# A fused attention and mixture-of-experts block: ScalarE and VectorE in another order, twelve front rows, eight gate products a tile

**Profiler page.** The page is one execution under the profiler, slowest core; times in us unless marked ns, Lnnn a source line. Parts: engine busy times, 40 slices in busy tenths (PEclk is TensorE's granted clock), DMA queues, the critical chain, the costliest instruction groups (busy, mean ns, idle before and its releaser), DMA issues.

```text
span 1020.5 us, 22864 instructions
## 1 busy us (share of the span) xinstructions
PE 940.0 (92%) x8250; PEld 619.0 (61%) x8250; DVE 585.0 (57%) x1071; ACT 520.7 (51%) x931; POOL 485.2 (48%) x413
## 2 busy tenths in 40 slices
PE   4979999999999768999979999999999999999994
PEld 3435555555556445666757776767666666767672
DVE  5879898989877765775545543333333333333332
ACT  4667888888888765634434532323232332323230
POOL 6467777777776553257845103323232323323232
PEclk9989999999999998999989999999999999999998
DMA  9688998899986446479998657667666666666653
GB/s 318 194 237 226 278 284 198 260 271 295 267 248 167 124 135 197 156 259 349 373 380 268 232 127 108 105 106 100 114 97 107 102 100 107 104 107 103 110 77 50
DMA packets 233008, 189.85 MB, mean 186 GB/s; under 512 B 169795, under 2 KB 170310, under 8 KB 232774
## 3 DMA queue, kind: packets, MB, share of 16 engines
q1 hardware_dynamic: 213424, 144.56, 51.2%
q0 software_dynamic: 17792, 42.74, 22.0%
q10 hardware_dynamic: 1686, 1.09, 0.4%
HBM read 61.30 MB, written 91.40 MB: 150 GB/s over the span
## 4 chain that ended last, share of the span: by engine, by line
PE 64%; DVE 12%; ACT 9%; DMA 8%; issue 3%; POOL 2%; SPq 1%; DVEq 0%; ACTq 0%; POOLq 0%
PE psum L457 56%; DMA arena<-in_ffn_w 4%; ACT arena L768 3%; PE psum L449 3%; PE psum L1441 2%; PE psum L1599 1%; DMA arena<-in_wqT 1%; DVE arena L1180 1%; ACT arena L790 1%; DMA out<-arena 1%; PE psum L1444 1%; DVE small L1183 1%; DVE arena L1371 1%; ACT arena L648 1%; DVE psum L1193 1%
## 5 line engine op out<-in xcount | busy, mean ns | idle before, releaser
L457 PE MATMUL psum<-arena 128*128 128x256 f16 (+3 forms) x5496 | 764.8, 300 | 20.0 <-ACT arena L740 11.0
L457 PEld LDWEIGHTS psum<-arena 128*128 128x128 f16 (+1 forms) x5496 | 473.2, 98 | 281.9 <-issue 15.9
L1013 POOL DMA_INDIRECT out<-arena x78 | 121.0, 1551 | 323.5 <-DVE arena L1427 323.2
L862 ACT ACTIVATE arena<-arena 128x512 f32 x78 | 56.2, 722 | 172.0 <-DVE arena L1427 172.0
L1409 DVE CAST arena<-arena 128x512 f16<-128x512 f32 x78 | 33.3, 427 | 163.2 <-ACT arena L847 163.2
L847 ACT ACTIVATE arena<-psum,small 128x256 f32<-128x256 f32 x156 | 65.4, 470 | 114.3 <-PE psum L457 114.3
L1427 DVE SCALAR_TENSOR_TENSOR arena<-psum,arena 128x512 f32<-128x512 f32 x78 | 58.6, 751 | 95.6 <-PE psum L457 93.8
L449 PE MATMUL psum<-small,arena 128*128 128x128 f16 x1104 | 78.2, 219 | 5.4 <-POOL arena L881 2.3
L886 POOL TENSOR_TENSOR arena<-arena 128x1024 f16<-128x1024 f32 x32 | 68.0, 2126 | 25.9 <-ACT arena L667 25.9
L992 POOL DMA_INDIRECT sorted_rows<-arena x64 | 66.0, 1031 | 18.6 <-issue 9.7
L449 PEld LDWEIGHTS psum<-small,arena 128*128 128x128 f16 x1104 | 63.9, 98 | 17.2 <-issue 9.1
(11 more groups left out here) (156 smaller groups left out, 985.5 us busy)
## 6 DMA issues: line engine op xcount, KB each, us to landing
sorted_rows<-arena SPq DMA_DIRECT2D x26, 804.0 KB, 5.3
arena<-in_ffn_w SPq DMA_DIRECT2D x72, 256.0 KB, 4.1
xrows<-arena SPq DMA_DIRECT2D x32, 512.0 KB, 3.0
arena<-in_x SPq DMA_DIRECT2D x56, 256.0 KB, 4.3
arena<-xrows SPq DMA_DIRECT2D x32, 256.0 KB, 6.2
out<-arena SPq DMA_DIRECT2D x32, 256.0 KB, 5.2
x_parts<-arena SPq DMA_DIRECT2D x24, 256.0 KB, 3.3
arena<-xrows POOLq DMA_DIRECT2D x18, 256.0 KB, 6.5
```

The source lines that it names most:

```text
L457: last = eng.matmul(dst, lhs(a, k), rhs(c, k), start=(n == 0), stop=(n == 3 * KB - 1))
L862: act.activation(wbias[:, u, :], downb[:, bass.ds(place, 1), :].rearrange("p o n -> p (o n)"), ACT.Copy, scale=slot_meta[:, n % NMETA, u, ...
L1013: pool.indirect_dma_start(out=out[:, :], out_offset=bass.IndirectOffsetOnAxis(ap=slot_meta[:, n % NMETA, u, 0:1].bitcast(U32), axis=0), in ...
```

**Starting point.**

| | us |
|---|---|
| median of three runs | 1022.38 |
| lowest, highest | 1021.37, 1025.39 |
| the profiled execution, its own time | 1022.18 |
| its span | 1020.5 |
| TensorE matmul busy | 940.0 (92%) |
| VectorE, ScalarE, GpSimd busy | 585.0, 520.7, 485.2 |

**Task.**

```python
def block(x, ctx, tau, delta, ...):          # x (4, 1024, 512), ctx (4, 64, 512), 16 heads of 32
    q, k, v = heads(layernorm(x) @ Wq.T + bq), heads(ctx @ Wk.T + bk), heads(ctx @ Wv.T + bv)
    p = softmax((q @ k.T * tau + delta) / sqrt(32))
    x = x + merge(p @ v) @ Wo.T + bo
    h = layernorm(x)
    scores = softmax(h @ gate_w.T)           # 8 experts, the best 2 of each row
    w, i = top_k(scores, 2); w = w / (w.sum() + 1e-20)
    routed = sum over the 2 of w * (silu(h @ up_w[i] + up_b[i]) @ down_w[i] + down_b[i])
    return x + routed + silu(h @ sh_up_w + sh_up_b) @ sh_down_w + sh_down_b
```

**Modification.** In the attention loop ScalarE casts the tile's weights ahead of the query output and no longer after the output transposes; the guess of the first layernorm comes earlier, since VectorE makes the moments one tile ahead. The casts of tiles 10 and 11 move from the loop's first tile to its second. In the last six tiles the probabilities are turned, copied and multiplied in two halves, high then low. On the sync queue the values are placed batch by batch, the stores of the first tiles come ahead of some loads, and 4 zero fills lie ahead of the loop instead of 8. Twelve rows, not eight, have a buffer of their own ahead of the scatter; the four new ones lie over the last expert's weights, whose cast waits for their scatter. The gate's 12 products a tile become 8: the high part of the rows is multiplied by both parts of the gate side by side (16 columns), the low part by the high part of the gate, and one addition in the routing sums the two halves. Some semaphores are merged.

```diff
@@ -39,7 +39,7 @@
 RBUF = ROW + TOPK
-RING, FRONT = 6, 8
+RING, FRONT = 6, 12
 FILLS = 13
@@ -129,6 +129,8 @@
 zero_row = att(ROW)
+logit_parts = att(TILES * 2 * E).rearrange("p (t h e) -> p t h e", t=TILES, h=2)
+assert cuts["att"] <= (PLACES - 2) * PLACE_W
 cuts["att"] = (PLACES - 2) * PLACE_W
@@ -176,7 +178,7 @@
 FIRST = TB + 1
-FIRST_FILLS, SECOND_FILLS = 8, 11
+FIRST_FILLS, SECOND_FILLS = 4, 12
 LAST_Q = TILES - KB - 3
@@ -270,7 +277,7 @@
 att_o = att_ps[:, :, 0:2 * DK].rearrange("p r (j n) -> p r j n", j=2)
-gate_ps = psum[:, 4, VW:VW + E]
+gate_ps = psum[:, 4, VW:VW + 2 * E].rearrange("p (h e) -> p h e", h=2)
 turn_ps = psum[:, 6, :]
@@ -497,27 +510,25 @@
                 sp.dma_start(kblk[r, h, :, :, j * SK:(j + 1) * SK], k_parts[r, h]).then_inc(kblk_ready, 16)
-        def place_values(u):
-            sp.wait_ge(v_split, u + 1)
-            for b in range(2 * u, 2 * u + 2):
-                src = slice(b % 2 * SK, (b % 2 + 1) * SK)
-                for j in range(2):
-                    r, c = slice(j * SK, (j + 1) * SK), slice(j * DK, (j + 1) * DK)
-                    for h in range(2):
-                        sp.dma_start(vblk[r, h, b, :, c], v_parts[src, h, u, :, c]).then_inc(vblk_ready, 16)
-
-        for f in range(FIRST_FILLS // 2):
+        def place_values(b):
+            sp.wait_ge(v_split, b // 2 + 1)
+            src = slice(b % 2 * SK, (b % 2 + 1) * SK)
+            for j in range(2):
+                r, c = slice(j * SK, (j + 1) * SK), slice(j * DK, (j + 1) * DK)
+                for h in range(2):
+                    sp.dma_start(vblk[r, h, b, :, c], v_parts[src, h, b // 2, :, c]).then_inc(vblk_ready, 16)
+
+        for f in range(FIRST_FILLS):
             fill(f)
...
         place_values(0)
-        for f in range(FIRST_FILLS // 2, FIRST_FILLS):
-            fill(f)
+        sp.wait_ge(xlo_done, TB + 1)
+        store_x(sp, TB)
         sp.wait_ge(ln1_done, TB + 2)
         sp.dma_start(xin[:, 1, :], x[TB + 3]).then_inc(xin_loaded[1], 16)
-        for m in range(TB, TB + 2):
-            sp.wait_ge(xlo_done, m + 1)
-            store_x(sp, m)
+        sp.wait_ge(xlo_done, TB + 2)
+        store_x(sp, TB + 1)
         for m in range(TB, TB + 2):
@@ -531,7 +542,7 @@
                 load_pair(sp, 0)
-            if m < TILES:
+            if 1 <= n and m < TILES:
                 sp.wait_ge(xlo_done, m + 1)
@@ -540,7 +551,12 @@
                              ).then_inc(wstage_loaded[(n + 1) % 2], 16)
-            if m + 2 < TILES:
+            if n == 0:
+                sp.wait_ge(ln1_done, m + 1)
+                sp.dma_start(xin[:, m % 2, :], x[m + 2]).then_inc(xin_loaded[m % 2], 16)
+                sp.wait_ge(xlo_done, m + 1)
+                store_x(sp, m)
+            if 1 <= n and m + 2 < TILES:
                 sp.wait_ge(ln1_done, m + 1)
@@ -556,16 +572,15 @@
             if n == TILES - 1:
-                sp.wait_ge(filled, 16 * 2 * FILLS)
-                sp.wait_ge(trash_zeroed, 32)
+                sp.wait_ge(zeroed, 16 * (2 * FILLS + 2))
                 for k in range(2):
...
                 load_pair(sp, 2)
-            if n == 1:
-                place_values(1)
-            if 2 <= n < 2 + FILLS - FIRST_FILLS:
-                fill(FIRST_FILLS + n - 2)
+            if 1 <= n < B:
+                place_values(n)
+            if 1 <= n < 1 + FILLS - FIRST_FILLS:
+                fill(FIRST_FILLS + n - 1)
             elif SECOND_FILLS <= n < SECOND_FILLS + FILLS:
@@ -577,6 +592,8 @@
                     sp.wait_ge(xrow_stored[k], 16 * (m // 2 + 1))
+                if m == FRONT_1:
+                    sp.wait_ge(gate_done, TILES)
                 load_pair(sp, m)
@@ -731,7 +748,7 @@
             act.wait_ge(gate_done, m + 1)
-            act.activation(logits[:, m, :], gate_ps, ACT.Copy, scale=1.0 / WSCALE).then_inc(logits_ready, 1)
+            act.activation(logit_parts[:, m], gate_ps, ACT.Copy, scale=1.0 / WSCALE).then_inc(logits_ready, 1)
@@ -753,8 +770,8 @@
                 act.wait_ge(w_split, 3)
-            if n == KB:
-                act.wait_ge(vblk_ready, 16 * 16)
+            if n == TB:
+                act.wait_ge(vblk_ready, 16 * 4 * B)
             act.wait_ge(wstage_loaded[n % 2], 16 * (n // 2 + 1))
@@ -765,7 +782,12 @@
             act.wait_ge(att_done, n)
-            act.activation(pT, probT_ps, ACT.Copy).then_inc(pT_ready, 1)
+            if n <= LAST_Q:
+                act.activation(pT, probT_ps, ACT.Copy).then_inc(pT_ready, 1)
+            else:
+                act.activation(pT[:, HI], probT_ps[:, HI], ACT.Copy).then_inc(pT_ready, 1)
+                act.wait_ge(pturn_lo, n - LAST_Q)
+                act.activation(pT[:, LO], probT_ps[:, LO], ACT.Copy).then_inc(pT_lo_ready, 1)
             if n > LAST_Q + 1:
@@ -776,23 +798,23 @@
                 guess_2(n)
+            if n == 1:
+                x_hi(TB + 2)
+                x_hi(TB + 3)
+            if n >= 1 and m < TILES:
+                guess_1(m % 2, m - TB)
+            weight_parts(n)
             if q < TILES:
                 q_out(q, 4 * (q // KB) - 4)
+            act.wait_ge(oturn_done, n + 1)
+            act.activation(oT, turn16_ps, ACT.Copy).then_inc(oT_ready, 1)
             if 1 <= n <= LAST_Q:
                 n_hi(n - 1)
+            if n > LAST_Q:
+                guess_2(n)
             if n == 0:
-                x_hi(TB + 2)
-            if m < TILES:
                 guess_1(m % 2, m - TB)
-            if n > LAST_Q:
-                weight_parts(n)
-            act.wait_ge(oturn_done, n + 1)
-            act.activation(oT, turn16_ps, ACT.Copy).then_inc(oT_ready, 1)
-            if n <= LAST_Q:
-                weight_parts(n)
-            else:
-                guess_2(n)
-            if m < TILES:
+            elif m < TILES:
                 x_hi(m)
@@ -827,6 +849,9 @@
             for c in chunks_of(n):
+                if c == LATE_CHUNKS - PER_PLACE:
+                    act.wait_ge(front_scattered, 32 * FRONT)
+                    act.wait_ge(turned, FRONT)
                 act.wait_ge(estage_loaded[c % 2], 16 * (c // 2 + 1))
@@ -929,23 +954,23 @@
                 p_lo(n + 1)
-            if n + KB + 2 < TILES:
-                q_lo(n + KB + 2)
-            if n == 0:
-                x_lo(TB + 2)
-            if 1 <= n <= LAST_Q:
-                n_lo(n - 1)
             if n < TILES:
...
                                    ).then_inc(wst_split, 1)
+            if n + KB + 2 < TILES:
+                q_lo(n + KB + 2)
+            if n == 1:
+                x_lo(TB + 2)
+                x_lo(TB + 3)
+            if 1 <= n <= LAST_Q:
+                n_lo(n - 1)
             if n > LAST_Q:
                 n_lo(n - 1)
-            if TB + n + 3 < TILES:
+            if 1 <= n < TILES - TB - 3:
                 x_lo(TB + n + 3)
             if n == SECOND_FILLS - 2:
-                pool.wait_ge(filled, 16 * FILLS)
-                pool.wait_ge(trash_zeroed, 32)
+                pool.wait_ge(zeroed, 16 * (FILLS + 2))
                 pool.iota(zero_row[:, D:D + 1].bitcast(I32), pattern=[[0, 1]], base=TOKENS + P,
@@ -1225,14 +1249,16 @@
                 norm_rows(n - 1)
+            m = TB + n + 3
             if n == 0:
-                split_values(1)
-                norm(TB + 2)
-            m = TB + n + 3
-            if m < TILES:
+                norm(m - 1)
                 moments(m)
...
                 norm(m)
+            if m + 1 < TILES:
+                moments(m + 1)
+            if n == 1:
+                split_values(1)
@@ -1253,7 +1279,8 @@
             dve.wait_ge(logits_ready, TILES)
-            dve.wait_ge(iotas_ready, 2)
+            dve.wait_ge(consts2, 2)
+            step(dve.tensor_tensor(logits, logit_parts[:, :, HI, :], logit_parts[:, :, LO, :], ALU.add))
             step(dve.tensor_copy(iota_f, iota_i))
@@ -1538,8 +1565,12 @@
                 pe.wait_ge(logits_ready, m)
-            split_products(pe, gate_ps, lambda part, k: nT[:, m % 2, part, k, :],
-                           lambda part, k: gate[:, part, k, :]).then_inc(gate_done, 1)
+            for k in range(KB):
+                pe.matmul(gate_ps, nT[:, m % 2, HI, k, :], gate[:, :, k, :], start=(k == 0), stop=False,
+                          skip_group_check=True)
+                last = pe.matmul(gate_ps[:, HI, :], nT[:, m % 2, LO, k, :], gate[:, HI, k, :], start=False,
+                                 stop=(k == KB - 1), skip_group_check=True)
+            last.then_inc(gate_done, 1)
@@ -1569,7 +1600,13 @@
             pe.wait_ge(pT_ready, m)
-            transposes(pe, probT_ps, phl[:, m % 2], PAIRS).then_inc(pturn_done, 1)
+            if m <= LAST_Q:
+                transposes(pe, probT_ps, phl[:, m % 2], PAIRS).then_inc(pturn_done, 1)
+            else:
+                for h, done in ((HI, pturn_done), (LO, pturn_lo)):
+                    for r in range(PAIRS):
```

(73 more changed lines are left out.)

**Effect.** Change in run time: +0.73%.

The changed kernel takes 1031.18 us (median of ten runs, 1024.84 to 1036.9) against 1022.36 us of the kernel before (1021.23 to 1028.47). The ratio is 1.0073, 95% interval 1.0048 to 1.0099: slower by 0.7%, where faster by 1.4% was forecast. The profiled execution took 1033.39 us, its span is 1031.7 us.

The account below looks back on a forecast made before the run. It took the 32 attention tiles as bound by TensorE (95% busy), but not alone; gains of 8, 6 and 4 us sum to 18, less 4 for costs, giving 1008 us, 998 to 1018 in 8 of 10 cases.

Parts of the forecast that it names:

- The rival that was named: Attention's transposing loads queue behind fills and first two tiles' later split; 1 us in about twenty tiles, 1028 us; slower 0.07.
- The step that failed: Attention loop: 4 us taken off for VectorE as next limit, four more zero fills, and one small routing addition.
- The full tiles, 8 us: Full attention tiles: earlier weight casts and moments bring back four fifths of 0.5 us a tile, 8 us.
- as the prediction feared: Full attention tiles: VectorE, at 9.2 us of a 10.2 us tile, becomes the next limit; part of 4 us off.
- The last six tiles, 6 us: Last six attention tiles: 1.87 us copy cut in two, high-half products start after the first; about 1 us a tile.
- The gate, 4 us: Gate in 32 tiles: four fewer products of 38 ns each, 4.9 us, of which 4 on TensorE's path.
- The twelve rows ahead of the scatter: Behind the attention: rows held ahead take waits from GpSimd that end on no path of TensorE; counted as nothing.

**Why the prediction was wrong.**

**The main cause.** The change makes the fp16 parts of tiles 10 and 11 one pass of the loop later and at the same time makes VectorE take the moments of x one tile earlier. The sync queue works in order. It stood before the store of tile 10's parts until 79.4 us, where the kernel before sent that store out at 70.9, and the load of x that VectorE needed next was behind it and went out at 84.3 us. VectorE waited 7.4 us for it, TensorE 8.4 us for VectorE's residual addition, and the second pass took 23.3 us where the kernel before takes 10.3. With those casts alone put back in the first pass the kernel took 1022.53 us instead of 1031.18, and its ratio to the kernel before went from 1.0073 to 0.9986 [0.9955, 1.0017]. That is the measured loss.

The load of x is not the only way by which the late casts cost time. With the casts left late but the rows of x loaded as soon as their buffer was free, VectorE's wait of 7.4 us was gone and tiles 0 to 2 took 31.9 us instead of 37.5, still 8.7 more than before: VectorE waited 3.3 us there for the late low part itself, and TensorE 4.0 us for the transposed x behind the late store. That kernel was still at 1029.01 us, since TensorE waited 15.9 us in all for the transposed x, and tiles 5 to 25 took 213.7 us in place of 205.3. The earlier moments are what makes VectorE need the load so soon; this is read from the waits, as no run put them back alone.

In tiles 2 to 5 there is a second cause. Of the 6.6 us lost there, 3.6 stayed with the casts put back, and none with the rows loaded early (30.2 us, against 31.3 in the kernel before) or with both (31.1): there the load of x stood on the queue behind four placements of values, which the change spreads over the passes, and a zero fill. The two were not tried apart.

**The clock made it larger.** After its waits TensorE ran at half clock: the granted clock is 0.77 from tile 0 to tile 2 of the changed kernel and 0.86 in the kernel before, and the twelve projection products took 4.45 and 5.30 us in these two passes where the same group takes 2.75 at full clock, 4.2 us more. One such group of 5.29 us stands in the kernel before too, so these groups explain 1.7 of the 14.3 us lost there. The Trainium skill, page "TensorE: Matmul & The Clock Gate", section "HAM oscillation — how this bites in real kernels", describes this: a wait on data lets the array throttle, and the next group of products starts cold. The trace agrees: 8.35 us of waiting, then 632 ns for each of twelve products, against 379 at full clock in 120 to 280 us of the kernel before.

**The rival that was named.** The prediction named the later split of the first tiles and loads queued behind fills as the strongest way to a slower time, and priced it at 1 us a tile in twenty tiles, 1028 us; slower had a chance of 0.07. The time was near, by luck in part, since only half of the mechanism was right: the split, not the fills. TensorE did not wait for the transposing loads at all, as that rival had it, but for VectorE's addition, 26.5 us, behind loads of x. With eight fills ahead of the loop in place of four the kernel took 1031.02 us, no better, and the load of x lands in a median of 4.2 us both in the slow kernel and in the one with the casts put back. The damage was not spread over twenty tiles but sat in the first five: 20.9 us there. The step that failed is therefore the one that took 4 us off for everything that the change adds, without asking when the sync queue would reach the next load of x. The windows of the kernel before had the DMA engines at 93 and 98%, and that was read as a full resource; it was the order of issue that bound. The fills had a smaller price: with eight ahead of the loop tiles 5 to 25 took 201.7 us in place of 205.3.

**The full tiles, 8 us.** The prediction expected 0.4 us a tile back from casting the weights where ScalarE idles and from making the moments a tile ahead. The mechanism was right. ScalarE's idle time ahead of the query output went from 20.6 to 2.1 us in 120 to 280 us and TensorE's wait for the probabilities from 10.6 to 2.3. The size was wrong, since VectorE became the limit at once, as the prediction feared but priced too low. From tile 5 to 25 the changed kernel took 205.3 us against 206.1, and 204.5 with the casts put back. A full tile without a late load takes 10.13 us while x is still being normalised and 9.84 behind that, against a mean of 10.4 and 9.94. So a clean tile gained 0.3 us and not 0.4, and six tiles of 10.52 to 11.20 us, whose load of x was late, took 4.8 us of it back. In the 10.13 us the chain of waits never leaves VectorE. The prediction put VectorE at 9.2 us a tile; by its windows (71.74 us of 80) it was 9.3 in a tile of 10.4, and it is 9.68 in a clean tile of the changed kernel.

**VectorE itself got slower.** Part of its gain was taken back by GpSimd. Two groups of the norm of the second layernorm, 200 to 290 us, in the kernel before and in the changed one:

```profile
L1207 DVE TENSOR_SCALAR arena<-arena,small 128x512 f32<-128x512 f32 x9 | 4.9, 546 | 0.3
```

```profile
L1231 DVE TENSOR_SCALAR arena<-arena,small 128x512 f32<-128x512 f32 x9 | 10.0, 1113 | 0.3
```

The same instruction takes 0.546 us in all 32 tiles before and 1.113 us here. In the changed kernel it took 0.93 to 1.12 us in the 17 tiles in which GpSimd worked through 0.8 us or more of it, and 0.55 to 0.61 in the other 15. In the timeline of the kernel before GpSimd is idle while it runs (204.9 to 205.9 us); in the changed kernel it starts at 210.55 us, while GpSimd's subtraction that began at 210.23 runs. The norm of the first layernorm gets 0.13 us shorter in return (772 to 643 ns). The net is 0.44 us in each tile of this stretch, as much as was expected back. The Trainium skill, page "SBUF — State Buffer", section "Who interferes with whom", has VectorE and GpSimd share a pair of ports by an exclusive lock, on which the later one waits until the other has ended. The trace agrees that the two interfere, but what it shows is a VectorE instruction of twice the length under a running GpSimd one, not one that waits until that ends: the subtraction that began at 210.23 us ended at 211.39, and 0.55 us behind that would be 211.94, but VectorE was done at 211.67. The measurement decides.

**The last six tiles, 6 us.** The prediction expected 1 us a tile from copying the probabilities in two halves. This was mis-sized. The split alone took 1.8 us off six tiles (58.4 to 56.6) and nothing off the time, 1.0011 [0.9994, 1.0029]; a clean pass got 0.42 us shorter, not 1. The wait for the copy is not all of the loss of these tiles: the half copies take 1.02 and 1.03 us against 1.87 for the whole. VectorE's wait for the product fell from 1.51 to 1.09 us in a clean pass, which is the 0.42, and its own work from there to the end of the residual addition takes 5.44 us as before. One fall of the granted clock to half cost 3 us in that kernel (12.34 against 9.36), as much as seven clean passes win; a shorter one in the kernel before cost 1.3 (11.04 against 9.78).

**The gate, 4 us.** Nothing came of it: the eight products alone gave 1.0006 [0.9983, 1.0029]. The prediction counted 0.15 us a tile for four products fewer and put most of it on TensorE's path, without following the chain of waits. The products became 0.1 us shorter, and the wait for the probabilities that follows them grew. In that stretch the end of a pass was set by VectorE and ScalarE.

**What was not priced at all** is the 6.3 us won ahead of tile 0. In the kernel before, ScalarE waited 5.4 us there for the store of a tile of x that stood behind eight placements of values, four zero fills and a load, and went out at 61.2 us; in the changed kernel four of the placements and the fills have moved into the loop, the store goes out at 53.5 us, and `oT` of tile 0, the copy of its turned heads, starts at 62.8 us in place of 69.1. With the casts put back it starts at 64.2, so the moved casts are not needed for it. With eight fills ahead, the store at 55.4 us, it starts at 65.7. The 6.3 us are 0.6% of the time and hide nearly as much loss again as was measured; that they come from the order on the queue is read from the waits and was not tried alone.

**The twelve rows ahead of the scatter**, which the prediction counted as nothing, were not tried alone. The shared expert and the slots took 633.4 us against 632.4, so nothing of size shows there.

**What stays open.** With the casts put back the kernel is level with the one before. Its profile wins 4.9 us ahead of tile 0 and loses 5.3 again up to tile 5; it wins 1.6 in tiles 5 to 25 and 2.0 behind the loop, and loses 1.3 in the last six tiles, where two passes took 12.53 and 12.18 us with falls of the clock. Such a pass of over 12 us stands in five of the six profiles that have the last six tiles in halves, and in neither of the two that have not, where the longest are 11.04 and 11.63. That points to the split, but each is one profile of its kernel, and the changed kernel itself had none (10.55).

**What to carry to other kernels.**

When work is made a tile earlier, find the load that feeds it and the place of that load on its in-order queue: everything ahead of it that waits for another engine now delays the new consumer. Look at issue times beside landing times: a busy share of 98% with landings of 4.2 us is not a queue that is late, but a load issued at 84.3 us in place of 73.5 is. Take a shortening of products for a gain only where the chain of waits passes through them in every pass; at 95% busy it passed them by.

**What the runs showed of the hardware.**

A VectorE tensor_scalar of 128x512 fp32 from SBUF to SBUF takes 546 ns with GpSimd idle and 1.11 us while a GpSimd subtraction runs, with no gap shown before it. An instruction whose large operands lie in PSUM was not touched by it: in the kernel before, the scaling of the heads (128x512, VectorE) took 0.70 us both beside 0.03 us of GpSimd's work (at 212.6 us) and beside GpSimd's work all through (at 296.0 us).

Waits of TensorE of 1.65 us or less beside small products (tiles 26 to 31) came ahead of a fall of its granted clock to half. In the kernel with the split alone it was busy 0.36 us of the 2 us from 350 to 352, and the clock was at half from 353 to 359 us; the pass before had the same longest wait and kept the full clock. That fall cost 3 us of a pass of 9.36.
